# A graph attention kernel on one core: the last tile's probabilities transposed by TensorE, the last four tiles normalised by VectorE

## The chip, the core and the metric

The kernel runs on one core of one Trainium2 chip. The metric is the time of one execution on the device in microseconds (us); a kernel is compared by the median of several runs. The core has four compute engines with an instruction queue each: TensorE (PE, matrix products and transposes; PEld is its loading of weights), VectorE (DVE), ScalarE (ACT) and GpSimd (POOL). A fifth queue, SyncE (SP), issues the DMA transfers here. The engines meet only at semaphores.

## The reference, cut to what matters

Eight graphs of 1024 nodes with 256 features go through the same two layers. `adj` is 1 where there is an edge.

```python
mask = adj == 0
for k in range(2):
    q = x @ Wq[k].T + bq[k]                      # 1024 x 128 for each graph
    kk = x @ Wk[k].T + bk[k]
    scores = q @ kk.T / sqrt(128)                # 1024 x 1024
    scores = where(mask, -1e10, scores)
    attn = where(mask, 0, softmax(scores))
    ctx = (attn @ x) @ Wc[k].T
    x = layer_norm(x + ctx) * ln_g[k] + ln_b[k]
return x
```

## The kernel before, in words

The graphs are worked in four pairs. A pair has four stages (`s`: two layers by two graphs, the sides), and a stage has eight tiles (`t`) of 128 rows of nodes, so a pair has `STEPS` = 32 tiles. Each engine's program runs the same list of steps `g`, and in a step it does its part for tiles of different age; that, written out by hand, is the whole order. Only the last pair (`last`) has an end where nothing of a next pair fills in. Its tiles are called 0 to 31 here, and tiles 24 to 31 are the last stage.

A tile goes this way. In step `g` TensorE makes `scores_ps` of tile g in six half-precision products. VectorE adds the penalty of missing edges, changes the sign, and keeps the row's extreme (`masked_scores`, L737, its accumulator goes to `neg_max`). ScalarE makes the bias of the row (L557) and the Exp into the PSUM tile `probs_ps` (L560), whose accumulator gives the row sum. There is one `probs_ps`: the next Exp waits until it is read. The probabilities are then split in a high and a low float16 half: ScalarE writes the high one (`halves16`, L571), VectorE the low one in the next step (L746). SyncE issues a DMA transpose of both halves into `landing[tile % 4]` (L380). Three steps after the scores (`LAG`) TensorE multiplies the transposed halves with `z`, the node features times Wc, in 24 matmuls (L972 to L974) into one of two `ctx_ps`. In the step after, VectorE adds the weighted context to the nodes (`y`, L768) and takes the moments (L781, L790). TensorE's product of tile u waits for y of tile u-2, since there are two `ctx_ps`. GpSimd normalises the tile in six operations (L476 to L490) and writes it to `nodes`. SyncE stores finished tiles by twos, 256 KB at a time (L395).

The last two tiles are normalised otherwise. GpSimd only gives the inverse deviation (`last_var_eps` L502, `last_rstd` L505), after its tile 29. VectorE does the rest in three passes each (L844, L849, L852) behind the loop, and one store of both tiles ends the program. `adj_in`, the landing place of adjacency tiles, is not in use by then, and neither are the two projection banks `proj_ps`.

Of the kernel before, what the change touches and what calls it, by code (L numbers as in the profile page):

```python
# [28 lines left out]
def gnn_kernel(nc, x, adj, wq, bq, wk, bk, wc, ln_g, ln_b, out):  # L29
    fp32 = mybir.dt.float32  # L30
# [61 lines left out]
    PRODUCT = 2.0 ** -14  # L92
    NORM_REACH = float(D) ** 0.5
# [6 lines left out]
    with ctx:  # L100
# [43 lines left out]
        wc_in = landing[1][:, :].rearrange("p (l a d) -> p l a d", l=L, a=DT)  # L144
        peaks = sb("peaks", [P, NG, TILES // 2])
# [32 lines left out]
        last_var_eps = sb("last_var_eps", [P, 2])  # L178
        last_rstd = sb("last_rstd", [P, 2])
# [48 lines left out]
        last_var_made = sem("last_var_made")  # L228
        last_rstd_made = sem("last_rstd_made")
# [126 lines left out]

        def exists(p, last, u):

            return u >= 0 and not (last and u >= STEPS)


        @block.sync
        def _(sp):
# [20 lines left out]
            def step(p, last, g):  # L384
# [58 lines left out]
            for made in range(4):  # L443
                for j in range(TILES // 2):
                    sp.wait_ge(stored[made][j], 16 * PAIRS // 2)
# [3 lines left out]
        def _(pool):  # L449
# [46 lines left out]
            for u in range(STEPS - 2):  # L496
                norm(PAIRS - 1, u)

            for i in range(2):
                u = STEPS - 2 + i  # L500
                pool.wait_ge(moments_made, (PAIRS - 1) * STEPS + u + 1)
                nc.gpsimd.tensor_tensor(last_var_eps[:, i:i + 1], moments[:, u % RING, 1:2], eps[:, :],  # L502
                                        ALU.add).then_inc(last_var_made, 1)
# [6 lines left out]
        def _(act):  # L510
# [30 lines left out]
            def step(p, last, g):  # L541
                if p > 0 or g > 0:
                    projections(p, groups_of(last, g))
                if exists(p, last, g):
# [7 lines left out]
                    if g > 0:  # L552

                        act.wait_ge(lows16_made, p * STEPS + g)
# [5 lines left out]
                    nc.scalar.activation(probs_ps[:, :], masked_scores[:, :], ACT.Exp,  # L560
# [4 lines left out]
                if exists(p, last, g):  # L565
# [16 lines left out]
        def _(dve):  # L582
# [135 lines left out]

            def step(p, last, g):
# [22 lines left out]
                if exists(p, last, g - 1):  # L742
# [17 lines left out]
                if exists(p, last, u):  # L760

                    r = u % RING
                    dve.wait_ge(ctx_made, p * STEPS + (u + 1))
                    dve.wait_ge(weighted, p * STEPS + (u + 1))
                    if u >= RING:

                        dve.wait_ge(nodes_made, p * STEPS + (u - RING + 1))
                    nc.vector.scalar_tensor_tensor(out=y[:, r, :], in0=ctx_ps[u % 2][:, 0:D],  # L768
                                                   scalar=weight[:, r:r + 1],
                                                   in1=nodes[node_set(p, u // TILES)][:, u % TILES, :],  # L770
# [7 lines left out]
                if exists(p, last, u):  # L778
                    r = u % RING
# [7 lines left out]
                if exists(p, last, u):  # L787
                    r = u % RING
# [49 lines left out]


            for i in range(2):  # L840
                r, t = (STEPS - 2 + i) % RING, TILES - 2 + i

                dve.wait_ge(last_rstd_made, i + 1)
                nc.vector.tensor_scalar(y[:, r, :], y[:, r, :], moments[:, r, 0:1], last_rstd[:, i:i + 1],  # L844
                                        ALU.subtract, ALU.mult).then_inc(last_norm_step, 1)

                dve.wait_ge(vectors_in, 32)
                dve.wait_ge(last_norm_step, 2 * i + 1)
                nc.vector.tensor_tensor(y[:, r, :], y[:, r, :], gain[:, L - 1, :],  # L849
                                        ALU.mult).then_inc(last_norm_step, 1)  # L850
                dve.wait_ge(last_norm_step, 2 * i + 2)
                nc.vector.tensor_tensor(nodes[node_set(PAIRS - 1, 1)][:, t, :], y[:, r, :], shift[:, L - 1, :],  # L852
                                        ALU.add).then_inc(last_tiles_made, 1)
# [3 lines left out]
        def _(pe):  # L857
# [71 lines left out]
            def step(p, last, g):  # L929
# [29 lines left out]
                if exists(p, last, u):  # L959
                    if u % TILES == 0:  # L960
# [69 lines left out]
```

## Time and profile before

| | |
|---|---|
| three runs, median (lowest to highest) | 741.51 us (741.44 to 743.85) |
| the profiled execution, its own time | 743.96 us |
| its span in the trace | 742.2 us |
| granted clock of TensorE | 0.52 in the stretch 16 to 20 us, 1.00 in 700 to 735 us |
| TensorE busy | 713.1 us, 96% |
| VectorE busy | 659.9 us, 89% |
| ScalarE busy | 496.3 us, 67% |
| GpSimd busy | 461.5 us, 62% |

The profile is of one execution of the program, by the hardware. Times in the rows are counted from the start of the span. "Busy" is the share in which an engine works on an instruction. The matmuls of TensorE overlap in a pipeline, so the distance of their starts says what one costs, not its duration. In a timeline row stand the start, the duration, the engine, the line of the code, the operation with the tiles it writes and reads, and in brackets how long the engine stood idle before it and what released it.

### The profile page before, as it was taken

The page shows a single profiled execution, that of the slowest core. Times are in us where ns is not written, and L with a number is a line of the kernel's source. Part 1 is how long each engine was busy: PE and PEld are TensorE (multiplying, and loading weights), DVE is VectorE, ACT ScalarE, POOL GpSimd, SP SyncE. Part 2 cuts the span into 40 slices and gives each one's busy share as a digit, 9 for nine tenths or more (in the row PEclk, how much of TensorE's full clock was granted, in tenths as well). Part 3 has the DMA queues.
Part 4 walks back from the last instruction along what each step waited for, and adds up shares of the span by engine and source line. Part 5 has one row for each costly group of instructions (what it writes and reads, how often), then busy time and mean ns, then how long its engine had stood idle before and what let it go on. Part 6 is the DMA issues. An engine that isn't in the chain of part 4 may idle for free.

```text
span 742.2 us, 15077 instructions
## 1 busy us (share of the span) xinstructions
PE 713.1 (96%) x5292; PEld 525.8 (71%) x5292; DVE 659.9 (89%) x1542; ACT 496.3 (67%) x774; POOL 461.5 (62%) x780
## 2 busy tenths in 40 slices
PE   5769999999999999999999999999999999999994
PEld 4447777777777777777777777777777777777763
DVE  5799899999999999998999989999999998888895
ACT  2547677676777767667676676767767676776661
POOL 4736666656656566656665656557565666656686
PEclk7889999999999999999999999999999999999999
DMA  8367695448998497546899588444989845456574
GB/s 303 151 198 172 146 253 113 87 118 171 223 224 204 103 258 160 105 87 165 199 234 216 127 213 213 103 97 102 219 206 221 192 90 110 86 110 105 120 165 100
DMA packets 294283, 120.00 MB, mean 162 GB/s; under 512 B 268480, under 2 KB 285888, under 8 KB 294208
## 3 DMA queue, kind: packets, MB, share of 16 engines
q1 hardware_dynamic: 293984, 118.51, 69.0%
q8 instruction: 42, 0.69, 0.4%
q0 software_dynamic: 224, 0.53, 0.2%
q14 instruction: 33, 0.27, 0.1%
HBM read 43.52 MB, written 8.39 MB: 70 GB/s over the span
## 4 chain that ended last, share of the span: by engine, by line
PE 89%; DVE 6%; issue 2%; POOL 2%; ACT 1%; DVEq 0%; ACTq 0%; POOLq 0%
PE proj_ps L861 21%; PE ctx_ps L974 14%; PE ctx_ps L972 14%; PE ctx_ps L973 14%; PE scores_ps L948 7%; PE scores_ps L951 7%; PE scores_ps L949 7%; PE proj_ps L903 3%; DVE halves L746 1%; DVE masked_scores L737 1%; DVE peaks L618 1%; PE ctx_ps L861 0%; PE scores_ps L980 0%; POOL centred L487 0%; POOL nodes L490 0%
## 5 line engine op out<-in xcount | busy, mean ns | idle before, releaser
L972 PE MATMUL ctx_ps<-z,landing 128*128 128x256 f16 x1024 | 279.4, 273 | 3.9 <-DVE y L768 2.6
L973 PE MATMUL ctx_ps<-z,landing 128*128 128x256 f16 x1024 | 279.4, 273 | 0.0
L974 PE MATMUL ctx_ps<-z,landing 128*128 128x256 f16 x1024 | 279.4, 273 | 0.0
L737 DVE CUSTOM_DVE_ANT_0 masked_scores<-scores_ps,penalty 128x1024 f32<-128x1024 f32 x128 | 156.7, 1224 | 49.4 <-PE scores_ps L951 47.2
L560 ACT ACTIVATE probs_ps<-masked_scores,exp_bias,minus_scale 128x1024 f32<-128x1024 f32 x128 | 154.7, 1208 | 4.3
L746 DVE SCALAR_TENSOR_TENSOR halves<-probs_ps,halves 128x1024 f16<-128x1024 f32 x128 | 156.1, 1220 | 1.2 <-ACT halves L571 1.2
L476 POOL TENSOR_TENSOR var_eps<-moments,eps 128x1 f32<-128x1 f32 x126 | 23.9, 190 | 204.0 <-DVE moments L790 204.0
L571 ACT ACTIVATE halves<-probs_ps 128x1024 f16<-128x1024 f32 x128 | 131.0, 1023 | 4.0
L972 PEld LDWEIGHTS ctx_ps<-z,landing 128*128 128x128 f16 x1024 | 100.3, 98 | 21.6 <-DVE y L768 5.8
L973 PEld LDWEIGHTS ctx_ps<-z,landing 128*128 128x128 f16 x1024 | 100.3, 98 | 16.4
L974 PEld LDWEIGHTS ctx_ps<-z,landing 128*128 128x128 f16 x1024 | 100.3, 98 | 11.7
L948 PE MATMUL scores_ps<-k_high,q_high 128*128 128x512 f16 x256 | 98.0, 383 | 6.3 <-DVE neg_max L737 3.3
L490 POOL TENSOR_TENSOR nodes<-centred,shift 128x256 f32<-128x256 f32 x126 | 92.8, 736 | 9.9
L949 PE MATMUL scores_ps<-k_low,q_high 128*128 128x512 f16 x256 | 98.0, 383 | 0.0
L487 POOL TENSOR_TENSOR centred<-normed,gain 128x256 f32<-128x256 f32 x126 | 91.5, 726 | 9.9
L525 ACT ACTIVATE proj_ps<-proj_ps,b_up 128x512 f32<-128x512 f32 x62 | 41.0, 662 | 82.0 <-PE proj_ps L861 82.0
L530 ACT ACTIVATE z<-proj_ps 128x512 f16<-128x512 f32 x63 | 37.5, 597 | 79.8 <-PE proj_ps L861 79.8
L484 POOL TENSOR_TENSOR normed<-centred,rstd 128x256 f32<-128x256 f32 x126 | 77.2, 613 | 9.9
L481 POOL TENSOR_TENSOR centred<-y,moments 128x256 f32<-128x256 f32 x126 | 77.2, 612 | 0.0
L951 PE MATMUL scores_ps<-k_high,q_low 128*128 128x512 f16 x256 | 77.1, 383 | 0.0
L479 POOL TENSOR_TENSOR rstd<-var_eps,minus_half 128x1 f32<-128x1 f32 x126 | 69.1, 549 | 9.9
L861 PE MATMUL proj_ps<-wcT_high,xT_high 128*128 128x256 f16 x252 | 68.7, 273 | 0.0
(128 smaller groups left out, 1192.1 us busy)
## 6 DMA issues: line engine op xcount, KB each, us to landing
adj_in<-in_adj SPq DMA_DIRECT2D x56, 512.0 KB, 4.4
nodes<-in_x SPq DMA_DIRECT2D x32, 256.0 KB, 4.7
out<-nodes SPq DMA_DIRECT2D x32, 256.0 KB, 4.6
nodes<-in_adj SPq DMA_DIRECT2D x8, 512.0 KB, 7.3
landing<-halves SPq DMA_TRANSPOSE x128, 3.7
landing<-in_L_gnn_Wc SPq DMA_DIRECT2D x2, 256.0 KB, 6.0
landing<-in_L_gnn_Wq SPq DMA_DIRECT2D x2, 128.0 KB, 3.7
landing<-in_L_gnn_Wk SPq DMA_DIRECT2D x2, 128.0 KB, 4.1
```

The costliest lines, as they stand in the source:

```text
L490: nc.gpsimd.tensor_tensor(nodes[node_set(p, s)][:, t, :], centred[:, :], shift[:, layer, :], ALU.add).then_inc(nodes_made, 1)
L560: nc.scalar.activation(probs_ps[:, :], masked_scores[:, :], ACT.Exp, bias=exp_bias[:, r:r + 1], scale=minus_scale[:, i:i + 1], accum_out=r ...
L571: nc.scalar.activation(halves16[g % 2][:, 0, :], probs_ps[:, :], ACT.Identity, scale=UP).then_inc(highs16_made, 1)
L737: nc.vector.tensor_tensor_reduce(out=masked_scores[:, :], in0=scores_ps[:, :], in1=penalty[s % 2][:, t, :], scale=-1.0 / SCALE, scalar=3e3 ...
L746: nc.vector.scalar_tensor_tensor(out=halves16[r][:, 1, :], in0=probs_ps[:, :], scalar=UP, in1=halves16[r][:, 0, :], op0=ALU.mult, op1=ALU. ...
L861: last = nc.tensor.matmul(ps, a, b, start=i == 0, stop=i == len(terms) - 1)
L948: nc.tensor.matmul(ps, qh[:, rows], kh[:, cols], start=True, stop=False)
L949: nc.tensor.matmul(ps, qh[:, rows], kl[:, cols], start=False, stop=False)
L951: done = nc.tensor.matmul(ps, ql[:, rows], kh[:, cols], start=False, stop=True)
L972: nc.tensor.matmul(ps, high, zz[:, i, 0, :], start=i == 0, stop=False)
L973: nc.tensor.matmul(ps, high, zz[:, i, 1, :], start=False, stop=False)
L974: done = nc.tensor.matmul(ps, low, zz[:, i, 0, :], start=False, stop=i == TILES - 1)
```

## The change

Three things are changed, all of them in the last steps of the last pair.

1. Tile 31 (`LATE`) takes another way. Its Exp writes `late_probs`, float32 in a strip of `adj_in`, and no longer waits for `lows16_made`. TensorE transposes the eight 128x128 blocks into the two `proj_ps` banks, four to a bank. ScalarE and VectorE split each bank into the high and low halves, 512 columns at a time, straight into `landing`. The DMA transpose of tile 31 is gone.
2. The last two products change places: position 30 holds tile 31 and position 31 holds tile 30 (`tile_of`).
3. The last four positions (`LATE_NORMS`) are normalised by VectorE, in two fused passes each: `last_centre`, (y - mean) * gain, right behind the moments, and `last_norm`, * rstd + shift, one position later; the last position does both in a row. GpSimd gives the four inverse deviations only. Tiles 28 and 29 are stored as a pair as before, tiles 31 and 30 each alone.

```diff
@@ sync, step @@
                 for side, j in pair:
+                    made = node_set(p, side)
                     if last and side == 1 and j == TILES // 2 - 1:
-                        sp.wait_ge(last_tiles_made, 2)
-                    else:
-                        sp.wait_ge(nodes_made, p * STEPS + (TILES * (2 + side) + 2 * j + 2))
-                    made = node_set(p, side)
+                        for i, a in enumerate((1, 0)):
+                            sp.wait_ge(last_tiles_made, LATE_NORMS - 1 + i)
+                            sp.dma_start(out_v[p * 2 + side, j][:, a, :],
+                                         nodes[made][:, 2 * j + a, :]).then_inc(stored[made][j], 16)
+                        continue
...
-                if exists(p, last, g - 1):
+                if exists(p, last, g - 1) and not (last and g - 1 == LATE):
                     transpose(p, g - 1)
@@ gpsimd @@
-            for u in range(STEPS - 2):
+            for u in range(STEPS - LATE_NORMS):
                 norm(PAIRS - 1, u)
 
-            for i in range(2):
-                u = STEPS - 2 + i
+            for i in range(LATE_NORMS):
+                u = STEPS - LATE_NORMS + i
+                r = tile_of(True, u) % RING
@@ scalar, step @@
-                    if g > 0:
+                    late = last and g == LATE
+                    if g > 0 and not late:
 
                         act.wait_ge(lows16_made, p * STEPS + g)
...
-                    nc.scalar.activation(probs_ps[:, :], masked_scores[:, :], ACT.Exp,
+                    nc.scalar.activation(late_probs if late else probs_ps[:, :], masked_scores[:, :], ACT.Exp,
...
-                if exists(p, last, g):
+                if last and g == LATE:
+
+                    act.wait_ge(ctx_made, p * STEPS + (g - RING + 1))
+                    for h in range(2):
+                        act.wait_ge(late_turned, h + 1)
+                        nc.scalar.activation(late_part(0, h), late_bank(h), ACT.Identity,
+                                             scale=UP).then_inc(late_highs, 1)
+                elif exists(p, last, g):
@@ vector @@
+            def last_centre(p, u):
...
+                nc.vector.scalar_tensor_tensor(out=y[:, r, :], in0=y[:, r, :], scalar=moments[:, r, 0:1],
+                                               in1=gain[:, L - 1, :], op0=ALU.subtract,
+                                               op1=ALU.mult).then_inc(last_norm_step, 1)
+
+            def last_norm(p, u):
...
+                dve.wait_ge(last_rstd_made, i + 1)
+                dve.wait_ge(last_norm_step, i + 1)
+                nc.vector.scalar_tensor_tensor(out=nodes[node_set(p, tile // TILES)][:, tile % TILES, :],
+                                               in0=y[:, r, :], scalar=last_rstd[:, i:i + 1],
+                                               in1=shift[:, L - 1, :], op0=ALU.mult,
+                                               op1=ALU.add).then_inc(last_tiles_made, 1)
...
-                if exists(p, last, g - 1):
+                if last and g - 1 == LATE:
+
+                    for h in range(2):
+                        dve.wait_ge(late_highs, h + 1)
+                        nc.vector.scalar_tensor_tensor(out=late_part(1, h), in0=late_bank(h), scalar=UP,
+                                                       in1=late_part(0, h),
+                                                       op0=ALU.mult, op1=ALU.subtract).then_inc(late_lows, 1)
+                elif exists(p, last, g - 1):
...
+                if last and STEPS - LATE_NORMS < u < STEPS:
+                    last_norm(p, u - 1)
+                if last and STEPS - LATE_NORMS <= u < STEPS:
+                    last_centre(p, u)
+                if last and u == STEPS - 1:
+                    last_norm(p, u)
@@ tensor, step @@
+                if last and g == LATE + 1:
+
+                    pe.wait_ge(probs_made, p * STEPS + g)
+                    for h in range(2):
+                        for i in range(TILES // 2):
+                            c = TILES // 2 * h + i
+                            done = nc.tensor.transpose(late_bank(h)[:, i, :], late_probs[:, c * P:(c + 1) * P],
+                                                       ident[:, :])
+                        done.then_inc(late_turned, 1)
...
-                    pe.wait_ge(transposed[u % RING], 16 * ((p * STEPS + u) // RING + 1))
+                    late = last and tile == LATE
+                    if not late:
+                        pe.wait_ge(transposed[tile % RING], 16 * ((p * STEPS + tile) // RING + 1))
                     for i in range(TILES):
-                        high, low = halvesT[u % RING][:, i, :], halvesT[u % RING][:, TILES + i, :]
+                        if late and i % (TILES // 2) == 0:
+                            pe.wait_ge(late_lows, i // (TILES // 2) + 1)
+                        high, low = halvesT[tile % RING][:, i, :], halvesT[tile % RING][:, TILES + i, :]
```

The lines move: after the change the context matmuls are L1040 to L1042, the y pass L832, the fused passes L760 and L770, the new transposes L1018.

TensorE's queue at the end of the program, before: the last scores (tile 31) and the first matmul of each of the last four products. `landing0` to `landing3` hold tiles 28 to 31.

```order
L951 MATMUL scores_ps<-k1_high,q1_low 128x512 x2
L972 MATMUL ctx_ps0<-z1,landing0 128x256 [waits transposed0,y_made]
...
L972 MATMUL ctx_ps1<-z1,landing1 128x256 [waits transposed1,y_made]
...
L972 MATMUL ctx_ps0<-z1,landing2 128x256 [waits transposed2,y_made]
...
L972 MATMUL ctx_ps1<-z1,landing3 128x256 [waits transposed3,y_made]
```

The same place after:

```order
L1005 MATMUL scores_ps<-k1_high,q1_low 128x512 x2
L1040 MATMUL ctx_ps0<-z1,landing0 128x256 [waits transposed0,y_made]
...
L1018 MATMUL proj_ps0<-ident,adj_in 128x128 [waits probs_made]
L1018 MATMUL proj_ps0<-ident,adj_in 128x128 x3
L1018 MATMUL proj_ps1<-ident,adj_in 128x128 x4
L1040 MATMUL ctx_ps1<-z1,landing1 128x256 [waits transposed1,y_made]
...
L1040 MATMUL ctx_ps0<-z1,landing3 128x256 [waits late_lows,y_made]
...
L1040 MATMUL ctx_ps0<-z1,landing3 128x256 [waits late_lows]
...
L1040 MATMUL ctx_ps1<-z1,landing2 128x256 [waits transposed2,y_made]
```

Eight transposes stand between the products of tiles 28 and 29, behind a wait for the Exp, and the products of tiles 30 and 31 have changed places.

VectorE's queue at the end of the program, from the y of the last but one position, before:

```order
L768 SCALAR_TENSOR_TENSOR y<-ctx_ps0,weight,nodes3 128x256 [waits nodes_made,weighted,ctx_made]
L781 BN_STATS stats<-y 128x6 [waits y_made]
L790 BN_AGGR moments<-stats 128x2 [waits stats_made]
L768 SCALAR_TENSOR_TENSOR y<-ctx_ps1,weight,nodes3 128x256 [waits nodes_made,weighted,ctx_made]
L781 BN_STATS stats<-y 128x6 [waits y_made]
L790 BN_AGGR moments<-stats 128x2 [waits stats_made]
L844 TENSOR_SCALAR y<-y,moments,last_rstd 128x256 [waits last_rstd_made]
L849 TENSOR_TENSOR y<-y,gain 128x256 [waits last_norm_step,vectors_in]
L852 TENSOR_TENSOR nodes3<-y,shift 128x256 [waits last_norm_step]
L844 TENSOR_SCALAR y<-y,moments,last_rstd 128x256 [waits last_rstd_made]
L849 TENSOR_TENSOR y<-y,gain 128x256 [waits last_norm_step,vectors_in]
L852 TENSOR_TENSOR nodes3<-y,shift 128x256 [waits last_norm_step]
```

The same place after:

```order
L832 SCALAR_TENSOR_TENSOR y<-ctx_ps0,weight,nodes3 128x256 [waits nodes_made,weighted,ctx_made]
L845 BN_STATS stats<-y 128x6 [waits y_made]
L854 BN_AGGR moments<-stats 128x2 [waits stats_made]
L770 SCALAR_TENSOR_TENSOR nodes3<-y,last_rstd,shift 128x256 [waits last_norm_step,last_rstd_made]
L760 SCALAR_TENSOR_TENSOR y<-y,moments,gain 128x256 [waits vectors_in,moments_made]
L832 SCALAR_TENSOR_TENSOR y<-ctx_ps1,weight,nodes3 128x256 [waits nodes_made,weighted,ctx_made]
L845 BN_STATS stats<-y 128x6 [waits y_made]
L854 BN_AGGR moments<-stats 128x2 [waits stats_made]
L770 SCALAR_TENSOR_TENSOR nodes3<-y,last_rstd,shift 128x256 [waits last_norm_step,last_rstd_made]
L760 SCALAR_TENSOR_TENSOR y<-y,moments,gain 128x256 [waits vectors_in,moments_made]
L770 SCALAR_TENSOR_TENSOR nodes3<-y,last_rstd,shift 128x256 [waits last_norm_step,last_rstd_made]
```

The six passes behind the last moments are three; the first of them writes the tile of the position before, and each y is followed by two passes that stood on GpSimd or at the end.

SyncE's queue from the stores of tiles 24 and 25 on, before:

```order
L395 DMA out_0<-nodes3 128x2x256 [waits nodes_made]
L380 DMA_TRANSPOSE landing2<-halves16_0 128x16x128 [waits ctx_made,lows16_made]
L380 DMA_TRANSPOSE landing3<-halves16_1 128x16x128 [waits ctx_made,lows16_made]
L395 DMA out_0<-nodes3 128x2x256 [waits nodes_made] x2
L395 DMA out_0<-nodes3 128x2x256 [waits last_tiles_made]
```

The same place after:

```order
L421 DMA out_0<-nodes3 128x2x256 [waits nodes_made]
L399 DMA_TRANSPOSE landing2<-halves16_0 128x16x128 [waits ctx_made,lows16_made]
L421 DMA out_0<-nodes3 128x2x256 [waits nodes_made]
L421 DMA out_0<-nodes3 128x2x256 [waits nodes_made,last_tiles_made]
L413 DMA out_0<-nodes3 128x256 [waits last_tiles_made] x2
```

One DMA transpose is gone, and the last store is two of half its size.

## Rows read from the trace of the kernel before

**Rows 1.** The page, part 1: busy us, share of the span, instructions.

```profile
PE 713.1 (96%) x5292; PEld 525.8 (71%) x5292; DVE 659.9 (89%) x1542; ACT 496.3 (67%) x774; POOL 461.5 (62%) x780
```

**Rows 2.** Chain of waits, last 8 us: start us, us, what.

```profile
735.29 0.73 POOL nodes L490
...
739.11 0.43 DVE nodes L852
```

**Rows 3.** Timeline of TensorE, end of the program and 603.72.

```profile
723.88 0.28 PE L972 MATMUL ctx_ps<-z,landing 128*128 128x256 f16 x1 [1.35 <-DVE y L768]
...
727.94 0.28 PE L972 MATMUL ctx_ps<-z,landing 128*128 128x256 f16 x1 [1.27 <-DVE y L768]
...
730.46 0.27 PE L974 MATMUL ctx_ps<-z,landing 128*128 128x256 f16 x1
731.93 0.27 PE L972 MATMUL ctx_ps<-z,landing 128*128 128x256 f16 x1 [1.20 <-DMA landing<-halves]
...
603.72 0.60 PE L903 MATMUL proj_ps<-ident,nodes 128*128 128x128 f32 x4
```

**Rows 4.** Timeline of VectorE, last 20 us.

```profile
722.03 0.08 DVE L737 DVE_READ_ACCUMULATOR2_ANT neg_max<- 128x1 f32 x1
...
723.74 0.63 DVE L776 TENSOR_TENSOR weight<-inverse,has_edge 128x1 f32<-128x1 f32 x1
...
726.08 1.23 DVE L746 SCALAR_TENSOR_TENSOR halves<-probs_ps,halves 128x1024 f16<-128x1024 f32 x1 [1.16 <-ACT halves L571]
...
734.75 0.48 DVE L768 SCALAR_TENSOR_TENSOR y<-ctx_ps,weight,nodes 128x256 f32<-128x256 f32 x1 [2.82 <-PE ctx_ps L974]
...
735.73 0.18 DVE L790 BATCH_NORM_AGGREGATE moments<-stats 128x2 f32<-128x6 f32 x1
```

**Rows 5.** Timeline of ScalarE, tile 31.

```profile
723.33 0.29 ACT L557 ACTIVATE exp_bias<-neg_max,exp_scale 128x1 f32<-128x1 f32 x1 [1.43 <-DVE halves L746]
...
724.81 0.19 ACT L560 ACTIVATION_READ_ACCUMULATOR probs_ps<-masked_scores,exp_bias,minus_scale 128x1 f32 x1
```

**Rows 6.** Timeline of GpSimd, last 20 us.

```profile
723.61 0.74 POOL L490 TENSOR_TENSOR nodes<-centred,shift 128x256 f32<-128x256 f32 x1
...
727.97 0.74 POOL L490 TENSOR_TENSOR nodes<-centred,shift 128x256 f32<-128x256 f32 x1
...
736.24 0.55 POOL L505 TENSOR_TENSOR last_rstd<-last_var_eps,minus_half 128x1 f32<-128x1 f32 x1
...
737.02 0.62 POOL L505 TENSOR_TENSOR last_rstd<-last_var_eps,minus_half 128x1 f32<-128x1 f32 x1
```

**Rows 7.** Groups by line and shape, ScalarE and VectorE: count, busy us, mean ns.

```profile
L530 ACT ACTIVATE z<-proj_ps 128x512 f16<-128x512 f32 x63 | 37.5, 597 | 79.8 <-PE proj_ps L861 79.8
...
L612 DVE SCALAR_TENSOR_TENSOR z<-proj_ps,z 128x512 f16<-128x512 f32 x63 | 42.7, 680 | 0.0
```

**Rows 8.** DMA: SyncE's timeline, the page's part 6, view of 739.3 to 742.2.

```profile
723.27 1.63 SPq L380 DMA_TRANSPOSE landing<-halves  x1
...
landing<-halves SPq DMA_TRANSPOSE x128, 3.7
...
GB/s 0 0 0 0 0 0 0 0 0 0 0 0 0 0 0 0 240 395 353 381 424 367 367 395 424 212 57 0 0 0 0 0 0 0 0 0 0 0 0 0
...
out<-nodes SPq DMA_DIRECT2D x1, 256.0 KB, 2.1
```

**Rows 9.** Timelines of VectorE and GpSimd at 67 us.

```profile
67.44 0.99 DVE L291 TENSOR_SCALAR penalty<-adj_in 128x1024 bf16<-128x1024 int32 x1
...
67.97 1.06 POOL L490 TENSOR_TENSOR nodes<-centred,shift 128x256 f32<-128x256 f32 x1
```

**Rows 10.** TensorE's timeline at 18 us; window 722 to 724 with its clock (PEclk).

```profile
18.40 0.63 PE L861 MATMUL ctx_ps<-xT_high,wqk_high 128*128 128x512 f16 x1
18.83 0.63 PE L861 MATMUL ctx_ps<-xT_low,wqk_high 128*128 128x512 f16 x1
...
722.00:724.00 2.00, 0.65 (x7) 0.34 (x6) 2.00 (x7) 0.64 (x2) 1.76 (x4) 1.00 0.53 161
```

More of the change, by code:

```diff
@@ L144, in gnn_kernel @@
         wc_in = landing[1][:, :].rearrange("p (l a d) -> p l a d", l=L, a=DT)
+        late_probs = adj_in[:, 0, :].bitcast(fp32)
         peaks = sb("peaks", [P, NG, TILES // 2])
@@ L177, in gnn_kernel @@
         rstd = sb("rstd", [P, 1])
-        last_var_eps = sb("last_var_eps", [P, 2])
-        last_rstd = sb("last_rstd", [P, 2])
+        last_var_eps = sb("last_var_eps", [P, LATE_NORMS])
+        last_rstd = sb("last_rstd", [P, LATE_NORMS])
         normed = sb("normed", [P, D])
@@ L228, in gnn_kernel @@
         last_var_made = sem("last_var_made")
+        late_turned = sem("late_turned")
+        late_highs = sem("late_highs")
+        late_lows = sem("late_lows")
         last_rstd_made = sem("last_rstd_made")
@@ L355, in gnn_kernel, with tile_of, late_bank, late_part @@
         BODY = range(TILES, STEPS + TILES)
+        LATE = STEPS - 1
+        def tile_of(last, u):
+            return {LATE - 1: LATE, LATE: LATE - 1}.get(u, u) if last else u
         def exists(p, last, u):
             return u >= 0 and not (last and u >= STEPS)
+        def late_bank(h):
+            return proj_ps[h][:, :].rearrange("p (c o) -> p c o", o=P)
+        def late_part(part, h):
+            first = TILES * part + TILES // 2 * h
+            return halvesT[LATE % RING][:, first:first + TILES // 2, :]
         @block.sync
@@ L444, in _ @@
                 for j in range(TILES // 2):
-                    sp.wait_ge(stored[made][j], 16 * PAIRS // 2)
+                    twice = made == node_set(PAIRS - 1, 1) and j == TILES // 2 - 1
+                    sp.wait_ge(stored[made][j], 16 * (PAIRS // 2 + twice))
         @block.gpsimd
@@ L495, in _ @@
                     norm(p, u)
-            for u in range(STEPS - 2):
+            for u in range(STEPS - LATE_NORMS):
                 norm(PAIRS - 1, u)
-            for i in range(2):
-                u = STEPS - 2 + i
+            for i in range(LATE_NORMS):
+                u = STEPS - LATE_NORMS + i
+                r = tile_of(True, u) % RING
                 pool.wait_ge(moments_made, (PAIRS - 1) * STEPS + u + 1)
-                nc.gpsimd.tensor_tensor(last_var_eps[:, i:i + 1], moments[:, u % RING, 1:2], eps[:, :],
+                nc.gpsimd.tensor_tensor(last_var_eps[:, i:i + 1], moments[:, r, 1:2], eps[:, :],
                                         ALU.add).then_inc(last_var_made, 1)
@@ L760, in step @@
                 if exists(p, last, u):
-                    r = u % RING
+                    tile = tile_of(last, u)
+                    r = tile % RING
                     dve.wait_ge(ctx_made, p * STEPS + (u + 1))
-                    dve.wait_ge(weighted, p * STEPS + (u + 1))
+                    dve.wait_ge(weighted, p * STEPS + (tile + 1))
                     if u >= RING:
-                        dve.wait_ge(nodes_made, p * STEPS + (u - RING + 1))
+                        dve.wait_ge(nodes_made, p * STEPS + (tile - RING + 1))
                     nc.vector.scalar_tensor_tensor(out=y[:, r, :], in0=ctx_ps[u % 2][:, 0:D],
                                                    scalar=weight[:, r:r + 1],
-                                                   in1=nodes[node_set(p, u // TILES)][:, u % TILES, :],
+                                                   in1=nodes[node_set(p, u // TILES)][:, tile % TILES, :],
                                                    op0=ALU.mult, op1=ALU.add).then_inc(y_made, 1)
@@ L778, in step @@
                 if exists(p, last, u):
-                    r = u % RING
+                    r = tile_of(last, u) % RING
                     dve.wait_ge(y_made, p * STEPS + (u + 1))
@@ L837, in _ @@
                     step(p, p == PAIRS - 1, g)
[L840 to L853, printed above, removed]
         @block.tensor
@@ L957, in step @@
                         projection(p, last, kind, j, of, n)
+                if last and g == LATE + 1:
[6 more added lines that the diff above has]
+                        done.then_inc(late_turned, 1)
                 u = g - LAG
                 if exists(p, last, u):
+                    tile = tile_of(last, u)
                     if u % TILES == 0:
```

13 lines of the change are left out of this document (12 added, 1 removed).

## The prediction

> **What bounds the kernel now.** I read the page first. TensorE is busy for 713.1 us of a span of 742.2, 96% [rows 1]: almost everything is a stream of matrix products, and nothing in it is touched before the last two or three tiles. So the question is only what the tail costs. Second, the chain of waits: from the last Exp on it leaves TensorE, runs through GpSimd's normalisations and ends in VectorE's L852 at 739.11 + 0.43 = 739.54 [rows 2]. The span ends 2.66 us later, with the last store. Third, the timelines engine by engine for the last 20 us. Four context products remain (tiles 28 to 31). Each is 24 matmuls; the 24th starts 2.52 us after the first (727.94 to 730.46), a pitch of 0.11 [rows 3]. Between them TensorE stands: 1.35 us before tile 29, because y of tile 27 comes late on VectorE; 1.2 us before tile 31, because its transposed probabilities are still in the DMA [rows 3]. VectorE then takes y of tile 31 at 734.75 and ends its moments at 735.91 [rows 4]. GpSimd is still writing tile 29 (from 735.29 to 736.02) [rows 2], and gives the inverse deviation for tile 30 at 736.24 + 0.55 = 736.79 [rows 6]. Six serial VectorE passes for two tiles follow, the last of 0.43 us [rows 2], 2.75 in all up to 739.54. So four things stand in line: the DMA transpose, the last product, GpSimd, the six passes and store.
>
> **Step 1, Exp of tile 31 comes earlier.** ScalarE waited 1.43 us for VectorE's low half of tile 30, which frees probs_ps, and began its bias at 723.33 [rows 5]. The low half started when the masked scores of tile 31 were done, at about 722.11 (722.03 and 0.08 for the accumulator) [rows 4]. The changed Exp goes to a strip of adj_in, so only the masked scores hold it: bias at 722.15, 1.18 earlier. Exp with its accumulator ended at 724.81 + 0.19 = 725.00 [rows 5]; now 723.82.
>
> **Step 2, TensorE's transposes.** They stand ahead of the product of tile 29 in TensorE's order, which began at 723.88 [rows 3]. Tile 29's product is queued behind the new wait for Exp, but Exp's end at 723.82 is where it began anyhow, so the wait costs nothing; if Exp kept its old time, the wait would cost 1.18. Four float32 transposes took 0.60 us with 0.27 for one alone [rows 3], a pitch of 0.11; eight occupy 0.88. The product of tile 29 starts at 724.75. The Trainium skill, "TensorE: Matmul & The Clock Gate", Part 4: PE-mode transpose, gives about 275 ns for a transpose in context; eight end to end by that would be 2.2 us in place of 0.88, 1.3 more. The measured row decides against it, since it shows 275 as a latency and not as a pitch.
>
> **Step 3, three products without a stand.** After the first four transposes (723.87 + 0.60 = 724.47) ScalarE makes a high half of 512 columns, 0.60 us, and VectorE a low one, 0.68 both from the same shape [rows 7]; the second pair follows behind, low half ready by about 725.1 + 2 x 0.68 = 726.5. The full-width low half ended at 726.08 + 1.23 = 727.3 [rows 4], with y of tile 28 behind it; that y now begins about 726.7 and, at 0.48, ends 727.2, before tile 31's product wants it at 727.38 (724.75 + 2.63). Cover of only 0.2 us: if the halves are slower, that stand comes back at its size. Tile 31 at 727.38, tile 30 at 730.01; tile 30's DMA transpose, issued at 723.27 and landing after 3.7 [rows 8], is there by 727. From first matmul to y is 734.75 - 731.93 = 2.82 [rows 3, 4], so the last y starts at 732.83, **1.92 us earlier**.
>
> **Step 4, the end.** From y to the end of the moments is 1.16 (734.75 to 735.91) [rows 4], now 733.99. Before, 3.63 us followed until 739.54. GpSimd now normalises no tile after 27 (tile 27 is written at 727.97 + 0.74 = 728.71) [rows 6] and is free: its two small operations take 0.88 (735.91 to 736.79), to 734.87. VectorE meanwhile writes the tile before and centres the last, two passes of 0.43 to 0.48, about the same 0.9. No row has the new pass; its bounds are the float32 pass from SBUF, 0.43 [rows 2], and the three-operand y, 0.48 at 734.75 [rows 4]; I take 0.45 as it has the first's places and the second's form. With a semaphore gap of 0.04 the end of work is 735.36, 1.37 after the moments in place of 3.63: **2.26 us saved**.
>
> **Step 5, the shared port.** VectorE's weight (one column, both inputs in SBUF) is normally 0.15 us but took 0.63 at 723.74, until 724.37, and GpSimd's L490 ended at 723.61 + 0.74 = 724.35 [rows 4, 6]. The reverse: L490 took 1.06 beside VectorE's L291 [rows 9], 0.33 more than its usual 0.73 [rows 2]. Each fused pass has two SBUF inputs, and the change puts the pass that writes tile 31 directly behind the moments, ahead of GpSimd's wake-up. GpSimd's var_eps may thus wait for it. Bounds: nothing (pow beside VectorE's L849 started before it and lost 0.07, 0.62 against 0.55) [rows 6], and both passes, 0.8. I take one pass, **0.4 lost**. Tile 28's centring may meet L490 of tile 27 as well, but has slack before the last y. The Trainium skill, "SBUF — State Buffer", SBUF: two separate sides, says that a VectorE operation with two SBUF inputs and a GpSimd operation that reads SBUF exclude each other for the whole instruction, whichever comes first. By it the loss would be 0.4 to 0.8; the long rows agree with it, the row of pow does not show it for an operation of one column.
>
> **Step 6, stores.** The last store lands 2.1 us after issue, and its bytes move in some 11 slots of 0.0725 us, 0.8 us for 256 KB [rows 8]. Half the bytes save 0.35 at the same rate; bounds 0 (a latency that does not shrink) and 0.4. The store of tile 31 is issued a microsecond before and should be past its queue. The pair 28, 29 goes out near 732. **0.35 saved**.
>
> **Sum.** 1.92 + 2.26 - 0.40 + 0.35 = 4.13 us. The profiled execution took 743.96 around its span of 742.2, 2.45 above the median 741.51 of the three runs; a tail moves both alike. Profiled after: 739.8, span 738.1. Median: 741.51 - 4.13 = **737.4 us**, 0.56% faster. Half a per cent, 3.7 us, is about what a measurement of this kernel can tell from no change, so the forecast lies hardly beyond it.
>
> **Rivals.**
> - *Forecast* (0.60): 3.6 to 4.6 saved, its own range 736.9 to 737.9.
> - *The port takes more* (0.22). GpSimd's var_eps waits for both passes (0.4 more) and tile 28's centring, at about 727.9 on the edge of L490 (727.97 to 728.71), waits for it; VectorE then reaches the last y up to 0.4 late. Saved 3.3, 738.2. For it the long weight; against it the hardly hindered pow.
> - *TensorE's tail fills less* (0.08). The halves come late or the transposes run at 0.27 each (8 x 0.27 - 0.88 = 1.3 lost). Saved 2.8, 738.7. Against it the pitch row.
> - *Less port, shorter pass, no lock* (0.06): 4.13 + 0.40 + 0.1 = 4.6 or more, 736.8.
> - *The clock falls* (0.04), the one that ends slower. TensorE stands from 722.5 to 723.87, does 0.9 of transposes, then products. If the granted clock is at its low level of 1.2 GHz when tile 29 begins, 72 matmuls double their pitch, as 512 columns took at the clock of 0.52 (0.43 at 18.40 to 18.83, against 0.22 at full clock by the 0.11 for 256) [rows 10]: 72 x 0.11 = 7.9 more, with the transposes 8.8. 741.5 - 4.1 + 8.8 = 746.2. It takes all of the gain from about 38 matmuls at the low level (4.13 / 0.11) and is slower by over half a per cent from about 71 (3.7 more), so it must fall with the product of tile 29. Against it: clock 1.00 through the 1.35 us stand [rows 10]. The Trainium skill, "TensorE: Matmul & The Clock Gate", Part 4, says that transposes do not count as busy for the gate, which speaks for this rival; no row here tells, since those of the body stand among products.
>
> **How the numbers follow.** Predicted is the forecast's 737.4. The port and TensorE cases are taken in up to 2.4 us saved, and the three runs of before themselves lie 2.4 us apart, so the range is 736.0 to 739.4; the clock is left out. Faster by over 0.5%: four fifths of the forecast's 0.60, the 0.06, and a little of the port's, 0.55. Slower: the clock, 0.04. The rest, 0.41, is within.
>
> **What would show it.** In the trace of after: Exp's accumulator ends near 723.8; eight transposes in under 1.2 us; three products whose first matmuls are 2.63 apart; the last y at 732.8; last_var_eps starting 0.07 after the moments (no lock) or 0.4 to 0.8; the last pass ends at 735.8 and the span 2.3 later. Wrong would make it: TensorE idle between those products, a clock below 1.00 before 732, or a var_eps that waits for two passes.

## The result and the profile after

| | before | after |
|---|---|---|
| median (lowest to highest), first six runs of each | 742.24 us (740.56 to 744.63) | 736.81 us (736.02 to 739.21) |
| ratio, 95% interval | | 0.9927 (0.9907 to 0.9947) |
| the same kernel once more, 12 runs beside 29 of before | 742.53 (739.88 to 745.85) | 739.08 (735.55 to 740.07) |
| ratio, 95% interval | | 0.9953 (0.9933 to 0.9972) |
| span of the profiled execution | 742.2 | 735.4 |

The change makes the kernel faster by some 0.5 to 0.7%: the medians are 5.43 us apart in the first measurement and 3.45 in the second. The page of after, first its span, then busy us, share and instructions:

```profile
span 735.4 us, 15095 instructions
...
PE 710.7 (97%) x5300; PEld 526.0 (72%) x5300; DVE 657.8 (89%) x1545; ACT 496.4 (67%) x775; POOL 457.8 (62%) x772
```

The spans differ by 6.8 us, more than the change can give. I read both traces from the front and set VectorE's masked scores side by side, tile by tile. The first lies at 29.99 us before and at 26.43 after. From the eighth tile to the last the trace of after is ahead by 2.51 or 2.52 us at every tile compared. So 2.5 us of the 6.8 arise in the first 75 us, where the steps are the same in both kernels. To leave that out, every kernel below is measured by its **tail**: from the start of VectorE's reading of the accumulator of tile 31's masked scores (722.03 before, [rows 4]) to the end of the span. It is 20.17 us before and 15.89 after, **4.28 less**, or 0.58% of 742.

VectorE after, answering to [rows 4]:

```profile
719.51 0.08 DVE L793 DVE_READ_ACCUMULATOR2_ANT neg_max<- 128x1 f32 x1
...
722.73 1.29 DVE L802 SCALAR_TENSOR_TENSOR landing<-proj_ps,landing 128x512 f16<-128x512 f32 x2 [0.34 <-ACT landing L599]
...
724.12 0.47 DVE L832 SCALAR_TENSOR_TENSOR y<-ctx_ps,weight,nodes 128x256 f32<-128x256 f32 x1
...
730.34 0.48 DVE L832 SCALAR_TENSOR_TENSOR y<-ctx_ps,weight,nodes 128x256 f32<-128x256 f32 x1 [0.42 <-PE ctx_ps L1042]
...
731.32 0.18 DVE L854 BATCH_NORM_AGGREGATE moments<-stats 128x2 f32<-128x6 f32 x1
731.42 0.47 DVE L770 SCALAR_TENSOR_TENSOR nodes<-y,last_rstd,shift 128x256 f32<-128x256 f32 x1
731.80 0.48 DVE L760 SCALAR_TENSOR_TENSOR y<-y,moments,gain 128x256 f32<-128x256 f32 x1
732.72 0.48 DVE L770 SCALAR_TENSOR_TENSOR nodes<-y,last_rstd,shift 128x256 f32<-128x256 f32 x1 [0.44 <-POOL last_rstd L533]
```

ScalarE, answering to [rows 5]:

```profile
719.63 0.29 ACT L586 ACTIVATE exp_bias<-neg_max,exp_scale 128x1 f32<-128x1 f32 x1 [0.24 <-DVE neg_max L793]
...
721.11 0.18 ACT L589 ACTIVATION_READ_ACCUMULATOR adj_in<-masked_scores,exp_bias,minus_scale 128x1 f32 x1
```

The bias of tile 31 starts 0.12 us after the accumulator of the masked scores, and the Exp ends at 721.29, 1.78 behind that mark. Before it was 2.97 (725.00 against 722.03).

TensorE, answering to [rows 3]:

```profile
721.35 1.09 PE L1018 MATMUL proj_ps<-ident,adj_in 128*128 128x128 f32 x8 [1.34 <-ACT adj_in L589]
722.27 0.27 PE L1040 MATMUL ctx_ps<-z,landing 128*128 128x256 f16 x1
...
724.89 0.27 PE L1040 MATMUL ctx_ps<-z,landing 128*128 128x256 f16 x1
...
727.51 0.27 PE L1040 MATMUL ctx_ps<-z,landing 128*128 128x256 f16 x1
```

One stand of 1.34 us is left, then the eight transposes, then products at 722.27, 724.89 and 727.51 without a gap. The last y starts 10.83 us behind the mark, against 12.72 before.

GpSimd, answering to [rows 6]:

```profile
725.45 0.92 POOL L517 TENSOR_TENSOR nodes<-centred,shift 128x256 f32<-128x256 f32 x1
...
731.58 0.35 POOL L530 TENSOR_TENSOR last_var_eps<-moments,eps 128x1 f32<-128x1 f32 x1 [1.25 <-DVE moments L854]
732.01 0.68 POOL L533 TENSOR_TENSOR last_rstd<-last_var_eps,minus_half 128x1 f32<-128x1 f32 x1
```

Beside VectorE's fused passes its one-column operations take 0.35 and 0.68 us in place of 0.18 and 0.55, and its write of tile 27 takes 0.92 in place of 0.74. The last store, answering to [rows 8]:

```profile
out<-nodes SPq DMA_DIRECT2D x2, 128.0 KB, 1.7
```

The work ends at 732.72 + 0.48 = 733.20, and 2.20 us later the span ends, against 2.66.

### The profile page after: what moved, and what is told of

Its sections match the earlier page's. It is cut to its first block, busy times and chain, and to the rows that moved or that the text cites. A ratio compares the mean times of both kernels' runs of the same rounds, so it can differ in the third digit from the quotient of the medians.

```text
span 735.4 us, 15095 instructions
## 1 busy us (share of the span) xinstructions
PE 710.7 (97%) x5300; PEld 526.0 (72%) x5300; DVE 657.8 (89%) x1545; ACT 496.4 (67%) x775; POOL 457.8 (62%) x772
## 4 chain that ended last, share of the span: by engine, by line
PE 90%; DVE 5%; issue 2%; ACT 1%; DMA 1%; SPq 0%; POOLq 0%; POOL 0%; ACTq 0%; DVEq 0%
PE proj_ps L915 22%; PE ctx_ps L1040 14%; PE ctx_ps L1042 14%; PE ctx_ps L1041 14%; PE scores_ps L1005 7%; PE scores_ps L1003 7%; PE scores_ps L1002 7%; PE proj_ps L957 4%; DVE halves L809 1%; DVE masked_scores L793 1%; DMA nodes<-in_x 1%; PE ctx_ps L915 0%; DVE peaks L654 0%; ACT exp_bias L586 0%; SPq L388 0%
## 5 line engine op out<-in xcount | busy, mean ns | idle before, releaser
L1040 PE MATMUL ctx_ps<-z,landing 128*128 128x256 f16 x1024 | 279.1, 273 | 0.1
L1042 PE MATMUL ctx_ps<-z,landing 128*128 128x256 f16 x1024 | 279.1, 273 | 0.0
L1040 PEld LDWEIGHTS ctx_ps<-z,landing 128*128 128x128 f16 x1024 | 100.2, 98 | 16.9 <-DVE y L832 1.2
L1042 PEld LDWEIGHTS ctx_ps<-z,landing 128*128 128x128 f16 x1024 | 100.2, 98 | 11.6
L517 POOL TENSOR_TENSOR nodes<-centred,shift 128x256 f32<-128x256 f32 x124 | 90.9, 733 | 9.7
L915 PE MATMUL proj_ps<-wcT_high,xT_low 128*128 128x256 f16 x252 | 68.7, 273 | 0.0
```

The costliest lines, as they stand in the source:

```text
L517: nc.gpsimd.tensor_tensor(nodes[node_set(p, s)][:, t, :], centred[:, :], shift[:, layer, :], ALU.add).then_inc(nodes_made, 1)
L915: last = nc.tensor.matmul(ps, a, b, start=i == 0, stop=i == len(terms) - 1)
L1040: nc.tensor.matmul(ps, high, zz[:, i, 0, :], start=i == 0, stop=False)
L1042: done = nc.tensor.matmul(ps, low, zz[:, i, 0, :], start=False, stop=i == TILES - 1)
```

## The experiments

Each is the changed kernel with the edit named (none in "once more"); the two with work in TensorE's stand are built on the late Exp. Of the edited kernels, those without a ratio ran once, in the profiled execution. What they gave, from the trace of each:

| kernel | mark at | span | tail | last y behind the mark | ratio to before (95%) |
|---|---|---|---|---|---|
| before | 722.03 | 742.2 | 20.17 | 12.72 | |
| after | 719.51 | 735.4 | 15.89 | 10.83 | 0.9927 (0.9907 to 0.9947) |
| after once more | 720.72 | 736.6 | 15.88 | 10.82 | 0.9953 (0.9933 to 0.9972) |
| transposes alone | 721.03 | 741.1 | 20.07 | 10.83 | 1.0003 (0.9982 to 1.0025) |
| fused passes alone | 721.59 | 739.4 | 17.81 | 12.68 | 0.9972 (0.9953 to 0.9991) |
| two tiles fused | 722.47 | 741.1 | 18.63 | 10.82 | |
| late Exp | 722.76 | 741.5 | 18.74 | 13.68 | |
| late Exp, matmuls in the stand | 721.88 | 739.0 | 17.12 | 12.00 | |
| late Exp, transposes in the stand | 720.67 | 737.8 | 17.13 | 12.01 | |
| natural order | 720.51 | 737.4 | 16.89 | 11.77 | |
| one store | 718.59 | 734.9 | 16.31 | 10.83 | |
| gain and shift in PSUM | 721.27 | 736.9 | 15.63 | 10.83 | |

**The changed kernel once more** (no edit).

> The changed kernel once more. The tail is measured from VectorE's reading of the accumulator of tile 31's masked scores to the end of the span: 20.17 us before (722.03 to 742.20), 15.89 after (719.51 to 735.40). Theory A, the change works in the tail alone and the 2.51 us that the profile of after is ahead at tile 31 already are scatter of the start: tail 15.9 within 0.1, ratio to before about 0.994, and the time at which tile 31's masked scores end lies anywhere from 717 to 724. Theory B, the change also makes the start 2.5 us faster by another layout of code or memory: tile 31's masked scores end at 719.5 within 0.5 again, and the ratio is 0.991.

Theory A holds. The tail came back within 0.01, while the mark moved by 1.2 us; over all the profiled executions it lies between 718.59 and 722.76, whatever the kernel, and before is among them. The medians of whole runs carry this scatter of the start, so they tell the size of the change only within about 0.2%. The granted clock is one thing that differs in the start: in the stretch 20 to 30 us it is 0.83 before, 1.00 after and 0.84 once more, where the marks are 722.03, 719.51 and 720.72. That it is the whole of the scatter is not shown.

**Transposes alone.** Tile 31's new way and the exchange stay. `LATE_NORMS` is 2, VectorE does three passes each behind the loop, and the pair is stored at once:

```diff
-    LATE_NORMS = 4
+    LATE_NORMS = 2
-                if last and STEPS - LATE_NORMS < u < STEPS:
-                    last_norm(p, u - 1)
-                if last and STEPS - LATE_NORMS <= u < STEPS:
-                    last_centre(p, u)
-                if last and u == STEPS - 1:
-                    last_norm(p, u)
```

> TensorE's transposes, the early Exp and the exchanged tiles alone; the last two tiles are normalised in three passes and stored as one pair as before. Theory of separate terms (the prediction's steps 1 to 3 stand by themselves): 1.9 us off the tail of before, 18.2. Rival, one chain on GpSimd: from the moments of tile 27 GpSimd normalises 27, 28 and 29 without a stand and gives the last inverse deviation about 14.8 us after the masked scores whatever TensorE does, so the tail stays 20.0 to 20.2 and the ratio is 1.000.

The theory of separate terms falls: 0.10 us, not 1.9. VectorE in this kernel:

```profile
731.86 0.48 DVE L831 SCALAR_TENSOR_TENSOR y<-ctx_ps,weight,nodes 128x256 f32<-128x256 f32 x1 [1.46 <-PE ctx_ps L1051]
...
732.84 0.18 DVE L853 BATCH_NORM_AGGREGATE moments<-stats 128x2 f32<-128x6 f32 x1
735.82 0.41 DVE L907 TENSOR_SCALAR y<-y,moments,last_rstd 128x256 f32<-128x256 f32 x1 [2.80 <-POOL last_rstd L532]
```

The last y does come 1.9 us earlier, and then VectorE stands for 2.80 us until GpSimd has the inverse deviation. GpSimd's last operation ends 15.61 us behind the mark, exactly as before.

**Fused passes alone.** Tile 31 by the DMA transpose, natural order, single stores in that order:

```diff
-        LATE = STEPS - 1
+        LATE = 10 ** 6
```

> The fused passes for the last four tiles and the single stores alone; tile 31 goes by the DMA transpose, in the old order. Theory of separate terms: 20.17 less 2.26 and 0.35, with 0.2 to 0.4 lost at the port, so a tail of 17.8 to 18.0. Rival, GpSimd and the last product bind only together: with GpSimd freed the last y at 12.72 us after the masked scores is what is left, and the tail is the same 17.7 to 17.9; but then this part and the other one add up to more or less than 4.28 according to what the other one gives.

Both expected the same, and it came: 2.36 less. What bounds now is TensorE, which waits for y of tile 28 before the product of tile 30 and for the DMA transpose before that of tile 31:

```profile
727.49 0.28 PE L1040 MATMUL ctx_ps<-z,landing 128*128 128x256 f16 x1 [1.26 <-DVE y L832]
...
731.45 0.27 PE L1040 MATMUL ctx_ps<-z,landing 128*128 128x256 f16 x1 [1.16 <-DMA landing<-halves]
```

The two parts alone give 0.10 + 2.36 = 2.46, together 4.28. Added to the fused passes, TensorE's half gives 1.92 (17.81 - 15.89): it is worth that only once GpSimd is out of the way.

**Two tiles fused.** `LATE_NORMS = 4` to `2`, nothing else.

> The changed kernel with LATE_NORMS = 2: GpSimd normalises tiles 28 and 29 as before, VectorE the last two positions in fused passes. Theory, one chain on GpSimd (the transposes alone left the tail at 20.07): the last inverse deviation comes 15.6 us after the masked scores as before, one fused pass of 0.5 and 2.2 of store follow: tail 18.3, so that taking tiles 28 and 29 off GpSimd is what pays for the transposes. Rival, the fusion is what pays and four or two is the same: tail 15.9 to 16.5.

The chain again, 18.63 against the 18.3 expected: the last inverse deviation comes 15.83 us behind the mark. VectorE before its last three passes:

```profile
737.41 0.48 DVE L770 SCALAR_TENSOR_TENSOR nodes<-y,last_rstd,shift 128x256 f32<-128x256 f32 x1 [2.95 <-POOL last_rstd L533]
```

So what pays most is that tiles 28 and 29 leave GpSimd: 18.63 - 15.89 = 2.74. But the fusion is not nothing. Against the transposes alone, with three passes and one store for the same two tiles, the tail is 1.44 shorter (20.07 - 18.63); 1.09 of it lies before the end of the last pass and 0.35 in the store.

**Late Exp.** The early Exp is undone by one condition:

```diff
-                    if g > 0 and not late:
+                    if g > 0:
```

> The changed kernel, but tile 31's Exp waits again for VectorE's low half of tile 30. Theory, TensorE's chain from the Exp on sets the end: bias 1.15 us later, all transposes, products and the end later by the same, tail 17.0. Rival, TensorE waits for y of tile 27 anyway and the products have slack: tail 15.9 to 16.2.

Neither: it cost 2.85 us, where the later bias explains 1.19 (1.31 behind the mark in place of 0.12). TensorE's transposes, and TensorE's clock in stretches around them (the number before the DMA share is PEclk):

```profile
725.78 1.52 PE L1018 MATMUL proj_ps<-ident,adj_in 128*128 128x128 f32 x8 [2.52 <-ACT adj_in L589]
```

```profile
core 0: us, PE busy (x) PEld busy (x) DVE busy (x) ACT busy (x) POOL busy (x), PEclk, DMA share, GB/s
723.20:725.70 2.50, 0.06 (x1) 0.00 (x0) 2.41 (x7) 1.60 (x3) 1.72 (x3) 1.00 0.42 116
725.70:726.30 0.60, 0.52 (x5) 0.52 (x6) 0.00 (x0) 0.03 (x1) 0.49 (x2) 1.00 1.27 289
726.30:729.60 3.30, 3.30 (x18) 2.56 (x17) 2.33 (x7) 1.19 (x2) 2.90 (x5) 0.50 0.32 72
729.60:732.00 2.40, 2.40 (x24) 2.11 (x22) 1.86 (x8) 0.00 (x0) 0.79 (x2) 0.98 0.31 109
```

The stand is 2.52 us. The transposes start at the clock of 1.00, at about 726.3 it falls to 0.50, the 1.2 GHz level, and the product of tile 29 runs so until 729.6. Its first two matmuls start 0.22 apart in place of 0.11:

```profile
727.09 0.42 PE L1040 MATMUL ctx_ps<-z,landing 128*128 128x256 f16 x1
727.31 0.42 PE L1041 MATMUL ctx_ps<-z,landing 128*128 128x256 f16 x1
```

Twelve matmuls go by before 729.65, in 2.56 us where 1.31 would do, and from the first transpose to the product it is 1.31 in place of 0.92: 1.64 in all. That was my rival of the slower side, brought about by an experiment: two runs with work in the stand test it.

```diff
                     pe.wait_ge(masked, p * STEPS + g)
+                    for _ in range(5):
+                        nc.tensor.matmul(scores_ps[:, 0:P], ident[:, :], ident[:, :], start=True, stop=True)
                     pe.wait_ge(probs_made, p * STEPS + g)
```

> As the kernel with the late Exp, with five float32 matmuls of the identity into the free scores_ps while TensorE stands before the transposes. Measured: the late Exp gave a tail of 18.74 us, 2.85 over the changed kernel, where 1.15 was expected; its clock was 1.00 until 726.3, then 0.50 until 729.6. Theory, the stand of 2.52 us lets the granted clock fall, and that costs the other 1.7: with work in the stand the clock stays at 1.00 and the tail is 17.0. Rival, the 1.7 is a wait of another kind and the clock only coincides: 18.7.

> The same with twenty float32 transposes of the identity, some 2.2 us, in place of the five matmuls. Theory, transposes are work like any other for the clock: 1.00 throughout, tail 17.0. Rival, they do not count, as the Trainium skill says in TensorE: Matmul & The Clock Gate, Part 4: the clock falls again and the tail is 18.7. The numbers of both are from the runs of the changed kernel and of the late Exp.

Both came out at 17.1, though the five matmuls took only 1.28 us and left a stand of 1.40. So work in the stand, on which nothing else depends, takes back 1.6 us, the size worked out from the rows: the clock was the cause. With transposes in the stand:

```profile
720.70:723.50 2.80, 2.65 (x25) 2.39 (x22) 2.77 (x9) 1.49 (x3) 2.09 (x3) 1.00 0.51 150
723.50:725.00 1.50, 1.31 (x12) 1.27 (x13) 0.07 (x1) 0.69 (x4) 1.27 (x3) 1.00 1.28 280
725.00:728.00 3.00, 3.00 (x29) 2.69 (x28) 2.86 (x9) 0.53 (x2) 2.14 (x4) 1.00 0.02 2
```

1.00 throughout: twenty transposes held the clock up as well as the matmuls did. The Trainium skill, in "TensorE: Matmul & The Clock Gate", Part 4: PE-mode transpose, says that a transpose does not count as busy in the same way; this run does not bear it out. In the changed kernel the stand is 1.34 us and the clock stays at 1.00.

**Natural order.** `tile_of` gives back `u`, stores as 30, 31.

> The changed kernel with tiles 30 and 31 in their natural order, stored in that order. Theory, the exchange is worth nothing here: in the trace of after tile 31's halves are ready at 723.9 and tile 30's DMA transpose, issued at 720.76, should land by 724.5, both before the product of position 30 can start at 724.89: tail 15.9. Rival, the landing of tile 30 is later than that start and the product waits: tail 16.0 to 16.9.

My theory fell: the exchange is worth 1.0 us. The product of tile 30, and SyncE's issue of its DMA transpose:

```profile
726.85 0.27 PE L1040 MATMUL ctx_ps<-z,landing 128*128 128x256 f16 x1 [0.78 <-DMA landing<-halves]
```

```profile
721.76 1.56 SPq L399 DMA_TRANSPOSE landing<-halves  x1
```

From issue to the released product is 5.09 us. In the trace of after it is the same: the transfer lands 5.0 us after its issue, near 725.8, where I had counted 3.7 and 724.5. 3.7 is the median of the whole program, and in the kernel before this very transfer took 3.7. So the change itself made it 1.3 us longer. The traces divide by the Exp: in all nine with the early one it lands after 4.9 to 5.1 us, in the five with the Exp at its old time (before, fused passes alone, the three of the late Exp) after 3.6 to 3.9. Which of the operations that the early Exp moves does it was not tested. In the changed kernel tile 31's product stands in that place, and its halves are there.

**One store** of 256 KB for tiles 30 and 31.

> The changed kernel with tiles 30 and 31 in one store of 256 KB at the end. Theory, the half store is worth the time its bytes move: tail 16.2 to 16.35, the rest behind the last pass 2.6 in place of 2.2. Rival, the latency does not depend on the size and two stores only cost issues: tail 15.8 to 15.9.

0.42 more, a little beyond the theory's range; from the last pass to the end it is 2.62 in place of 2.20.

**Gain and shift in PSUM.** ScalarE copies both vectors to `scores_ps` once the late halves are made, so the fused passes read one operand from SBUF:

```diff
+                    for at, v_sb in ((0, gain), (1, shift)):
+                        nc.scalar.activation(scores_ps[:, at * HALF:at * HALF + D], v_sb[:, L - 1, :],
+                                             ACT.Identity).then_inc(late_vectors, 1)
...
-                                               in1=gain[:, L - 1, :], op0=ALU.subtract,
+                                               in1=scores_ps[:, 0:D], op0=ALU.subtract,
```

> The changed kernel with gain and shift of the last layer copied by ScalarE to the free scores_ps, so that the fused passes have one SBUF input. In the trace of after GpSimd's last_var_eps takes 0.35 and last_rstd 0.68 beside them, 0.19 and 0.55 alone. Theory of the shared port: both fall to 0.19 and 0.55, GpSimd's last write of tile 27 from 0.92 to 0.73, and the tail is 15.6. Rival, the lengthening is not of the port (a busy semaphore or the reading of y and moments): 0.35 and 0.68 stay and the tail is 15.9.

GpSimd's last two operations, as the theory of the port has them:

```profile
733.34 0.19 POOL L531 TENSOR_TENSOR last_var_eps<-moments,eps 128x1 f32<-128x1 f32 x1 [1.75 <-DVE moments L860]
733.61 0.55 POOL L534 TENSOR_TENSOR last_rstd<-last_var_eps,minus_half 128x1 f32<-128x1 f32 x1
```

The tail is 15.63, 0.26 less than after and the shortest of all. That is far below what timing whole runs can tell; it is shown in the trace alone.

**Filling the last stand.** y of tile 27 goes ahead of tile 31's masked scores, y of tile 28 ahead of the late halves, and the transposes stand behind 15 of the 24 matmuls of tile 29. The mark moves with this edit, so here the tail counts from the start of the reading of tile 30's Exp accumulator (21.54 before, 17.25 after).

> The changed kernel with TensorE's last stand filled: y of tile 27 ahead of tile 31's masked scores, y of tile 28 ahead of the late halves, and the eight transposes in the middle of the product of tile 29. Measured from the start of the reading of tile 30's Exp accumulator on ScalarE (20.66 less in the clock of the trace: 720.66 before, 718.15 after) the tail is 21.54 before and 17.25 after. Theory, TensorE's chain sets the end: products begin at +1.7, about +5.2 and +7.9 in place of +4.12, +6.74 and +9.36, 1.5 less; VectorE, nearly full in after between 722.2 and 729.9, then becomes the bound and leaves 0.7 to 0.9: tail 16.4. Rival, VectorE was already the bound or the masked scores come late by as much: tail 17.1 to 17.4.

(The words "20.66 less" in it are a slip; the marks are the two starts given.) 17.42, so nothing was won in the tail (ratio 0.9938, 0.9918 to 0.9958). TensorE and VectorE:

```profile
722.80 0.27 PE L1044 MATMUL ctx_ps<-z,landing 128*128 128x256 f16 x1 [0.56 <-DMA landing<-halves]
...
724.44 1.04 PE L992 MATMUL proj_ps<-ident,adj_in 128*128 128x128 f32 x8
```

```profile
725.76 1.29 DVE L817 SCALAR_TENSOR_TENSOR landing<-proj_ps,landing 128x512 f16<-128x512 f32 x2 [1.44 <-ACT landing L599]
```

TensorE now waits for the DMA transpose of tile 29, not for y of tile 27. The transposes come 0.9 us later behind the Exp's mark than in after (4.06 against 3.20), and VectorE stands 1.44 us for the late halves. From there on it is VectorE that bounds, as the theory had it: its last y starts without a wait, 12.28 behind the Exp's mark against 12.19 in after.

> The filled stand and gain and shift in PSUM together. Theory, the port's 0.3 at the end and about 0.2 earlier come on top, since VectorE is the bound: tail from tile 30's Exp accumulator 15.9 to 16.2, ratio to before 0.992 to 0.993. Rival, with the stand filled the port waits are hidden elsewhere: 16.4.

17.10 (ratio 0.9953, 0.9934 to 0.9973), while PSUM alone gives 16.99 by the same mark. The port's term came on top as the theory said: 17.42 - 17.10 = 0.32, so the rival, that the port's waits are hidden, falls. Both numbers were too low because both took the gain of the filled stand for granted, and it adds nothing here either.

## Why the prediction was right, and where its steps were not

The median fell in the range, and faster was forecast. The tail is the better test: it gave 4.28 where the sum said 4.13. That 736.81 lies so near 737.4 is in part luck, since the two medians of the first measurement are 5.43 apart, and 1.15 of that is not of the tail; the second gives 3.45. The profiled execution took 737.24 where 739.8 was forecast, which is the 2.5 us of the start. The ends of the range, 736.0 and 739.4, come out of no sum of the prediction: 2.4 us saved would be 739.1.

The sum holds by stretches. The last y starts 1.89 earlier (forecast 1.92), from the moments to the end of the last pass it is 1.93 less (3.63 to 1.70; forecast 2.26 - 0.40 = 1.86), and behind it 0.46 less (2.66 to 2.20; forecast 0.35). By the steps:

- *Step 1, the Exp*: the accumulator ends 1.78 us behind the mark; 1.79 was worked out. Right. The late Exp had been priced at 1.18; it costs 2.85, because the clock falls with it. The early Exp is thus worth more than the step gave it.
- *Step 2, transposes*: the product of tile 29 starts 2.76 behind the mark, forecast 2.72. The eight transposes take 0.92 up to it, so the pitch of the row decides, as the prediction had it. The 275 ns of the Trainium skill, "TensorE: Matmul & The Clock Gate", Part 4: PE-mode transpose, are the time of one (0.27 in the rows).
- *Step 3, three products*: 2.62 apart, last y at 10.83 against 10.80 forecast. The times were right, but the 1.92 is a gain of the tail only together with step 4: alone the step gives 0.10. And the sentence that tile 30's transpose "is there by 727" failed: its 3.7 us became 5.0, so it is there some 6.3 us behind the mark, not 4.94. By the natural order its product starts at 6.34, 0.96 later than it would behind the one before. The exchange of tiles, which the prediction had given no price, hid it.
- *Step 4, the end*: 1.70 from the moments to the last pass in place of 1.37, of which 0.29 is the port, since with the port free it is 1.41.
- *Step 5, the port*: 0.4 was taken, 0.26 measured by PSUM. One-column operations do feel it, by 0.16 and 0.13 at the end, each beside one of the two passes. The sign that the prediction named was no good: last_var_eps starts 0.08 after the moments, as for "no lock", and the wait stands in its duration. The trace agrees in kind with the rule of the Trainium skill in "SBUF — State Buffer", SBUF: two separate sides. Of the prediction's two long rows, the one beside L291 is of an operation with one tensor input, so it was not a case of that rule on two inputs.
- *Step 6, stores*: 0.42 for 0.35.
- *The clock rival* did not occur in the changed kernel. It can: it came with a stand 1.2 us longer. But its price was far too high. The prediction let all 72 matmuls run at the low level, 8.8 us with the transposes; in the late Exp twelve did, it cost 1.6, and the tail of 18.74 is still shorter than the 20.17 of before.

The sum was right because it followed the engines jointly from event to event. Its terms do not say what each part of the change is worth alone.

## What to carry to other kernels

When a second engine's chain ends close behind the first, a fix of the first can give nothing alone (0.10 here) and its full worth (1.92) once the second is shortened too. Follow the second chain to its end before pricing a fix, and test each part alone. Compare traces from a mark just before the change when the start scatters by more than the change gives. Shortening a wait ahead of a block of matmuls can pay twice, since a long stand can also cost the clock.

## What the runs showed of the hardware

- A stand of TensorE of 1.34 us left the granted clock at 1.00. After one of 2.52 us it fell to 0.50 for 3.3 us, 0.5 us after the transposes had begun, and that cost 1.6 us of end time. Float32 transposes in the stand kept it up as matmuls did.
- GpSimd operations of one column wait for VectorE passes with two SBUF inputs: 0.19 and 0.55 us became 0.35 and 0.68, and went back when one input lay in PSUM.
- The DMA transpose of tile 30 landed 3.6 to 3.9 us after its issue in the five traces with the Exp of tile 31 at its old time, and after 4.9 to 5.1 us in the nine with the early Exp. The cause is open.
